# Attention units placed between the projection matmuls of the next group of heads

## The edit

The order of the weight slices becomes v, q, k for heads 0 to 3, then the same for heads 4 to 7, and so on. Unit u of attention needs only one head group and one block; units 0 to 12 get their scores after matmul group 20, 26, 32, 38, 44 and so on to 92. The exponentials of a unit follow in the next and the third group, its transposes four groups later and its product with v five groups later. Units 13 to 15 and the rest of unit 12 come behind the last projection. Inside the projections the matmuls have three PSUM banks (0 to 2), the transposes of q and k one bank (3), and a unit the other four. The units run one at a time there; from unit 12 on two are in flight. A unit's context (float32) is written over the q and k that it has used. The row maximum for quantizing is taken by unit. Other things move too: two context tiles are transposed before the output projection's first part (0 and 1), tile 2 at its head and tiles 3 to 7 after its first five groups; the input tiles for the residual are loaded when the context under them is read; the first rounded slice of the output weights is made after units 13 to 15; half of the 24 mean-of-weights passes beside the projections go to VectorE, where before it was 8 of the 24; the fence and the drains are gone.

```diff
-    qT, kT = tview(32, 16), tview(64, 16)
-    vS = PV(96, 128, 8 * D, BF16).rearrange("p (t f) -> p t f", t=8)
+    vS = [PV(96 + 8 * g, 128, 4096, BF16).rearrange("p (t c) -> p t c", t=8) for g in range(4)]
+    qk = PV(32, 128, 32768, BF16).rearrange("p (b g s h t c) -> p b g s h t c", b=4, g=4, s=2, h=4, t=2)
+    ctx = PV(32, 128, 16384, F32).rearrange("p (b g i c) -> p b g i c", b=4, g=4, i=2)
...
-    ropeQ = [PV(192 + i, 128, 512, BF16) for i in range(2)]
+    qscr = PV(104, 128, 2048, BF16)
+    ropeA, ropeB = PV(187, 128, 512, F32), PV(189, 128, 512, F32)
+    ropeQ = [PV(191 + i, 128, 512, BF16) for i in range(2)]
+    ropeT = pm[3].bitcast(BF16)
+
+    def kind(i):
+        return i // NTC % 3
+
+    def v_no(i):
+        return 8 * (i // 24) + i % NTC
+
+    def rope_no(i):
+        return 16 * (i // 24) + 8 * (kind(i) - 1) + i % NTC
+
+    def base(u):
+        return 24 * (u // 4) + 20 + 6 * (u % 4)
+
+    unit_at = {base(u): u for u in range(13)}
+    def oring(r):
+        return PV((112, 120)[r % 2] if r < 16 else (96, 120)[r % 2], 128, 2048, F32)
...
-    Pb = [PV(128 + 3 * i, 128, 1536, BF16) for i in range(2)]
-    PTb = [PV(134 + 3 * i, 128, 1536, BF16) for i in range(2)]
-    ctx_f = [PV(140 + 8 * i, 128, D, F32) for i in range(4)]
-    ctxq_b = [PV(172 + 4 * i, 128, D, BF16) for i in range(2)]
+    Pb = [PV(184, 128, 1536, BF16), PV(112, 128, 1536, BF16)]
+    PTb = [PV(193, 128, 1536, BF16), PV(115, 128, 1536, BF16)]
+    ctxq_b = [PV(176, 128, D, BF16), PV(187, 128, D, BF16)]
+    mcx = scol(32).rearrange("p (t g) -> p t g", t=8)
+
+    def second(u):
+        return int(u >= 12 and u % 2)
+
+    def at_bank(u):
+        return 0 if second(u) else 4
...
-    wo2 = [PV(o, 128, 8192, BF16) for o in (180, 140, 156, 180)]
+    wo2 = [PV(o, 128, 8192, BF16) for o in (128, 144, 160, 180)]
...
-        e.drain().then_inc(S("end_sp"), 1)
-
-        fence_wait(e, 1)
+        e.wait_ge(S("mean_abs"), 60)
...
-        e.wait_ge(S("at_s"), 16)
+            if r >= 2 and r % 2 == 0:
+                e.wait_ge(S("mean_abs"), 48 + r // 2)
+            elif r >= 2:
+                e.wait_ge(S("dn_part"), r // 2)
+            if r == 16:
+                e.wait_ge(S("at_pv"), 8)
+            e.dma_start(out=oring(r), in_=wo_u[r] if r < 16 else wdn_u[r - 16]).then_inc(S("om_ld%d" % (r % 2)), 16)
         for tc in range(NTC):
+            e.wait_ge(S("ctx_b"), 2 * (tc // 2) + 2)
...
         mean_total(0, pq)
 
-        e.wait_ge(S("tr_cp"), 16)
-        for i in range(96):
-            w, tc = i // NTC, i % NTC
-            if tc == 0:
-                e.wait_ge(S("qk_quant"), 4 * (w + 1))
-            if 4 <= i < 68:
-                e.wait_ge(S("qk_ev"), i - 3)
-            elif i >= 68:
-                e.wait_ge(S("v_ev"), i - 67)
-            for k in range(KD):
-                mm = e.matmul(pm[i % 4][:], actT[:, k, tc, :], wq2[w % 2][:, k * 512:(k + 1) * 512],
-                              start=k == 0, stop=k == KD - 1)
-            mm.then_inc(S("qk_mm"), 1)
-            if 1 <= i <= 64:
-                e.wait_ge(S("ropeQ"), i)
-                e.wait_ge(S("tr_cp"), ntr - 1)
-                transposes(e, ntr % 2, ropeQ[(i - 1) % 2], 4).then_inc(S("tr"), 1)
-                ntr += 1
-            if i == 67:
-                mean_total(1, pq)
-        e.drain().then_inc(S("end_pe"), 1)
-
-        fence_wait(e, 1)
+        def turn_rope(r):
+            e.wait_ge(S("ropeQ"), r + 1)
+            e.wait_ge(S("tr_cp"), 16 + r)
+            for j in range(4):
+                tr = e.transpose(ropeT[:, j * 128:(j + 1) * 128], ropeQ[r % 2][:, j * 128:(j + 1) * 128], identb)
+            tr.then_inc(S("tr"), 1)
 
         def at_scores(u):
-            b, g = u // 4, u % 4
-            t0, t1 = 2 * b, 2 * b + 1
-            if u >= 2:
-                e.wait_ge(S("at_ev"), 2 * (u - 1))
-                n = ctx_turned(u - 2)
-                if n is not None:
-                    e.wait_ge(S("ctx_cp"), 2 * (n + 1))
-            sb = 3 * (u % 2)
...
+            elif u:
+                e.wait_ge(S("at_ev"), 2 * u if u < 13 else 2 * (u - 1))
+            if u == 15:
+                e.wait_ge(S("ctx_cp"), 2)
+            sb = at_bank(u)
             e.matmul(pm[sb][:], identb, mask0.unsqueeze(1).broadcast_to([128, 4, 128]), start=True, stop=False)
...
-        def at_values(u):
-            b, g = u // 4, u % 4
-            sb = 3 * (u % 2)
-            P, PT = Pb[u % 2], PTb[u % 2]
+        def at_turns(u):
+            sb, P = at_bank(u), Pb[second(u)]
             t_p0, t_p1 = pm[sb].bitcast(BF16), pm[sb + 1].bitcast(BF16)
             e.wait_ge(S("at_exp"), 8 * u + 4)
             for h in range(4):
@@ -463,38 +459,72 @@
             for h in range(8):
                 tr = e.transpose(t_p1[:, h * 128:(h + 1) * 128], P[:, 512 + h * 128:512 + (h + 1) * 128], identb)
             tr.then_inc(S("at_tr"), 1)
-            c0, c1 = pm[sb + 2], pm[6 + u % 2]
+
+        def at_values(u):
+            g, b = u // 4, u % 4
+            sb, PT = at_bank(u), PTb[second(u)]
+            c0, c1 = pm[sb + 2], pm[sb + 3]
+            e.wait_ge(S("v_ev"), 8 * g + 2 * b + 2)
+            if u == 6:
+                e.wait_ge(S("isw"), 2)
...
-        at_scores(0)
-        for u in range(16):
+        e.wait_ge(S("tr_cp"), 16)
+        for i in range(96):
+            w, tc = i // NTC, i % NTC
+            if tc == 0:
+                e.wait_ge(S("qk_quant"), 4 * (w + 1))
+            if i >= 3 and kind(i - 3):
+                e.wait_ge(S("qk_ev"), rope_no(i - 3) + 1)
+            elif i >= 3:
+                e.wait_ge(S("v_ev"), v_no(i - 3) + 1)
+            for k in range(KD):
+                mm = e.matmul(pm[i % 3][:], actT[:, k, tc, :], wq2[w % 2][:, k * 512:(k + 1) * 512],
+                              start=k == 0, stop=k == KD - 1)
+            mm.then_inc(S("qk_mm"), 1)
+            if i and kind(i - 1):
+                turn_rope(rope_no(i - 1))
+            if i in unit_at:
+                if unit_at[i] == 6:
+                    e.wait_ge(S("at_ev"), 12)
+                    mean_total(1, pm[7])
+                at_scores(unit_at[i])
+            if i - 4 in unit_at:
+                at_turns(unit_at[i - 4])
+            if i - 5 in unit_at:
+                at_values(unit_at[i - 5])
+        turn_rope(63)
+        for u in range(12, 16):
             if u < 15:
                 at_scores(u + 1)
+            at_turns(u)
             at_values(u)
-            if ctx_turned(u) is not None:
-                turn_ctx(ctx_turned(u), 3 * (u % 2))
+            if u in (13, 14):
+                turn_ctx(u - 13, 4 * (u - 13))
 
...
-                    turn_ctx(t, 2 * (t - 6))
+            if i == 0:
+                turn_ctx(2, 0)
             if tc == 0:
                 e.wait_ge(S("o_quant"), 4 * (w + 1))
             if w == 0:
-                e.wait_ge(S("ctx_cp"), 2 * (tc + 1))
+                e.wait_ge(S("ctx_cp"), max(4, 2 * (tc + 1)))
...
+            if i < 5:
+                turn_ctx(i + 3, 2 if i % 2 == 0 else 0)
             if w == 3 and tc >= 3:
...
+        def at_exp(u, half):
+            sb = at_bank(u)
+            P, bi, rs = Pb[second(u)], biasc[u % 2], rsumc[u % 2]
+            e.wait_ge(S("at_bias"), u + 1)
+            if u == 13:
+                e.wait_ge(S("at_pv"), 24)
+            elif u:
+                e.wait_ge(S("at_tr"), 2 * u if u < 13 else 2 * (u - 1))
+            for h in range(4):
+                if half == 0:
+                    src, dst = pm[sb][:, h * 128:(h + 1) * 128], P[:, h * 128:(h + 1) * 128]
+                else:
+                    src = pm[sb + 1 + h // 2][:, (h % 2) * 256:(h % 2 + 1) * 256]
+                    dst = P[:, 512 + h * 256:512 + (h + 1) * 256]
+                c = 4 * half + h
+                e.activation(out=dst, in_=src, func=AF.Exp, bias=bi[:, c:c + 1], scale=RSC,
+                             accum_out=rs[:, c:c + 1]).then_inc(S("at_exp"), 1)
+
         for i in range(97):
             w, tc = i // NTC, i % NTC
-            if 1 <= i <= 64:
-                j = i - 1
-                e.wait_ge(S("tr"), TR_QK + i)
-                h0 = (j // NTC % 4) * 4
-                e.activation(out=(qT if j < 32 else kT)[:, h0:h0 + 4, j % NTC, :],
-                             in_=ptb[j % 2][:, 0:512].rearrange("p (h c) -> p h c", h=4), func=AF.Copy).then_inc(
+            j = i - 1
+            if i and kind(j):
+                r = rope_no(j)
+                e.wait_ge(S("tr"), TR_QK + r + 1)
+                if r == 0:
+                    e.wait_ge(S("qk_a"), 6)
+                e.activation(out=qk[:, j % NTC // 2, j // 24, kind(j) - 1, :, j % 2, :],
+                             in_=ropeT[:, 0:512].rearrange("p (h c) -> p h c", h=4), func=AF.Copy).then_inc(
                                  S("tr_cp"), 1)
-            elif i > 64:
-                j = i - 1
+            elif i:
                 e.wait_ge(S("qk_mm"), i)
```

(222 more changed lines are left out.)

74 lines of the change are left out of this document (12 added, 62 removed).

## What the kernel has to compute

```python
def attn_part(x):                                  # x: (4, 2048, 2048) after a layernorm
    h = rmsnorm(x, attn_norm_w)
    qkv = bitlinear(h, qkv_w).reshape(B, S, 3, 16, 128)   # 8-bit activations, ternary weights
    q, k, v = qkv[:, :, 0], qkv[:, :, 1], qkv[:, :, 2]    # 16 heads of 128
    q, k = apply_rope(q, cos, sin), apply_rope(k, cos, sin)
    # 8 blocks of 256 tokens in a sequence: each block attends to itself alone, causally
    ctx = softmax(mask(qb @ kb.T * 128 ** -0.5)) @ vb
    x1 = x + bitlinear(ctx, o_w)                   # scale of a token: max |ctx| over all 2048 features
    gate, val = split(rmsnorm(x1, ffn_norm_w) @ ffn_up_w.T)
    return x1 + bitlinear(silu(gate) * val, ffn_down_w)
x = x + attn_part(layernorm(x))
x = x + ternary_ffn(layernorm(x))                  # scales of 64 weights; 2048 -> 2 x 8192 -> 2048
```

## The kernel as it stood

| | before |
|---|---|
| median of 3 runs | 3066.82 us (3063.87 to 3066.95) |
| the profiled execution | 3068.68 us |
| its span, slowest core | 3067.0 us |
| spans of the cores | 3055.4 to 3067.0 us |
| PE busy | 2775.1 us (90%) |
| DVE busy | 1715.1 us (56%) |
| ACT busy | 1686.6 us (55%) |
| projection matmuls, busy (L417) | 344.7 us |

### Profiler output for the unedited kernel

One profiled execution on the slowest core, in us unless ns is written; L12 is line 12 of the kernel. 1 busy time (PEld: TensorE's weight loads), 2 busy tenths in 40 slices (PEclk: granted clock), 3 DMA queues, 4 the chain that ended last, 5 costly groups with the idle time before them and its releaser, 6 DMA issues.

```text
span 3067.0 us, 43250 instructions; the slowest of 8 cores (3055.4 to 3067.0 us)
## 1 busy us (share of the span) xinstructions
PE 2775.1 (90%) x15814; PEld 1403.1 (46%) x15814; DVE 1715.1 (56%) x2382; ACT 1686.6 (55%) x1621; POOL 113.9 (4%) x198
## 2 busy tenths in 40 slices
PE   0039999669999999799989999999999999999999
PEld 0024444444444444344445555555555555555554
DVE  5757760576423112461656666666666666555655
ACT  5678886367411441456656666666666665444443
POOL 0000000000011000010000000000000000000000
PEclk9999999769999999899999999999999999999999
DMA  9977762028299995465533333333333334444442
GB/s 310 332 247 235 246 206 96 15 64 281 42 188 220 224 205 76 130 192 191 204 127 138 133 131 136 138 138 138 132 131 136 138 138 152 165 167 163 161 169 96
DMA packets 79583, 500.83 MB, mean 163 GB/s; under 512 B 10256, under 2 KB 11536, under 8 KB 25872
## 3 DMA queue, kind: packets, MB, share of 16 engines
q1 hardware_dynamic: 53488, 370.14, 35.3%
q0 software_dynamic: 25888, 127.94, 17.1%
HBM read 506.43 MB, written 25.17 MB: 173 GB/s over the span
## 4 chain that ended last, share of the span: by engine, by line
PE 86%; DVE 5%; DMA 5%; issue 3%; ACT 1%; SPq 0%; DVEq 0%; ACTq 0%; POOLq 0%
PE pm L645 29%; PE pm L536 14%; PE pm L700 14%; PE pm L417 11%; PE pm L597 6%; PE pm L576 5%; DMA arena<-wq_u 4%; PE pm L523 4%; DVE arena L998 2%; DVE arena L1001 1%; DVE arena L995 1%; PE pm L386 0%; PE pm L690 0%; PE pm L478 0%; ACT arena L716 0%
## 5 line engine op out<-in xcount | busy, mean ns | idle before, releaser
L998 DVE TENSOR_TENSOR arena<-arena 128x2048 bf16<-128x2048 bf16 (+5 forms) x826 | 877.3, 1069 | 95.5 <-DVE arena L998 45.1
L645 PE MATMUL pm<-arena 128*128 128x512 bf16 x4096 | 910.1, 380 | 4.7 <-DVE arena L1369 2.1
L911 ACT ACTIVATE arena<-arena 128x2048 bf16<-128x2048 f32 x192 | 366.6, 1909 | 558.6 <-DVE arena L998 558.4
L645 PEld LDWEIGHTS pm<-arena 128*128 128x128 bf16 x4096 | 396.5, 98 | 461.8 <-issue 12.0
L700 PE MATMUL pm<-arena 128*128 128x512 bf16 x2048 | 452.5, 379 | 0.2 <-issue 0.2
L536 PE MATMUL pm<-arena 128*128 128x512 bf16 x2048 | 442.6, 379 | 0.0
L998 DVE TENSOR_TENSOR arena<-arena,pm 128x512 f32<-128x512 f32 (+1 forms) x350 | 221.6, 681 | 341.9 <-PE pm L536 337.3
L914 ACT ACTIVATE arena<-arena 128x2048 bf16<-128x2048 f32 x192 | 366.6, 1910 | 63.7 <-PE pm L645 37.1
L417 PE MATMUL pm<-arena 128*128 128x512 bf16 x1536 | 344.7, 381 | 10.1 <-DVE arena L995 10.1
L536 PEld LDWEIGHTS pm<-arena 128*128 128x128 bf16 x2048 | 200.2, 98 | 240.9
L700 PEld LDWEIGHTS pm<-arena 128*128 128x128 bf16 x2048 | 198.4, 98 | 227.6 <-issue 0.9
(11 more groups left out here) (118 smaller groups left out, 1711.6 us busy)
## 6 DMA issues: line engine op xcount, KB each, us to landing
arena<-wgu_u SPq DMA_DIRECT2D x128, 1024.0 KB, 4.8
arena<-wq_u SPq DMA_DIRECT2D x88, 1024.0 KB, 10.7
arena<-wpr_u SPq DMA_DIRECT2D x64, 1024.0 KB, 4.8
arena<-wdn_u SPq DMA_DIRECT2D x56, 1024.0 KB, 7.3
arena<-wup_u POOLq DMA_DIRECT2D x64, 512.0 KB, 7.5
arena<-x POOLq DMA_DIRECT2D x24, 1024.0 KB, 12.8
arena<-wo_u POOLq DMA_DIRECT2D x16, 1024.0 KB, 8.3
arena<-wo_u SPq DMA_DIRECT2D x16, 1024.0 KB, 5.6
```

The costliest lines, as they stand in the source:

```text
L645: mm = e.matmul(pm[o % 5][:], kc(wqg[u % 3])[:, k, :], zT[th][:, k, :, :].rearrange("p t c -> p (t c)"), start=k == 0, stop=k == KD - 1)
L911: e.activation(out=wab[n % 2], in_=stg[n % 2], func=AF.Abs).then_inc(S("tw_abs"), 1)
L998: return e.tensor_tensor(out=out, in0=a, in1=b, op=op)
```

## Timing with the edit

The edit saved 1.5% of the run time.

The changed kernel takes 0.9846 of the time of the kernel before (95% interval 0.9828 to 0.9864): 3066.8 us became about 3020 us by that ratio, 3018.2 us in the profiled execution (3017.33 us in another). The forecast was 3013 us with a range of 2994 to 3036 us.

What follows compares the result with a forecast made beforehand. Projections were taken as bound by TensorE, attention (150 us) by the hand-over between engines. 150 - 32 - 13 - 45 - 6 = 54 us saved gives 3013 us, range 2994 to 3036 us.

Steps and rivals of the forecast that it cites:

- Units inside cost their TensorE time: Projections: each attention unit moved in costs an estimated 2.7 us of TensorE, 32 us for 12.
- Stops of TensorE in the projections: Projections: after two weight slices rounded in a row, then exponentials, a unit's transposes arrive late; 13 us of stalls.
- ScalarE's added work: Projections: ScalarE gets about 4 us a unit on top of a load of 82%.
- The stage behind the projections: Tail after the projections: units 12 to 15, rounding of output weights and three context tiles take some 45 us.
- The output projection: Output projection: six context tiles now turned inside it add 6 us.
- The clock: Attention before the change: granted clock of 0.57 to 0.59; the change keeps the clock up for 12 units.
- The danger named: Projections: scarce banks let late hand-overs stop TensorE, clock 0.57; half so adds 130 us, about 3090 us; slower 0.03.
- the last two terms: Behind the projections: the tail of some 45 us, and 6 us added in the output projection.
- that first term: Projections: 32 us of TensorE for 12 units and 13 us of stalls.

## Review

### Why the prediction was right, and where its terms were off

The main cause of the measured gain is that 12 of the 16 attention units left a stage of their own, in which TensorE waited 61 of 150 us for other engines and ran at a mean clock of 0.67, and went between matmul groups that TensorE had to run anyway. With the same new order and layout but no unit between the matmuls the kernel took 1.0049 (1.0029 to 1.0069) of the time of before, with all twelve 0.9846 (0.9828 to 0.9864). From the first projection matmul to the last of the output projection these two took 630.2 and 567.8 us, and 609.7 us with four units inside: 5.1 to 5.2 us for each unit moved, 62 us for twelve. From that the new order, with the context tiles that it moves, takes back 15 us: with no unit inside these stages took 630.2 us, and in the kernel before 614.8 us. The net is 47 us.

Point by point:

- Units inside cost their TensorE time. Forecast from columns: 2.7 us each, 32 us. Measured in the timeline: 1.31 for scores, 0.67 for transposes, 0.67 for values, 2.65 us, 31.8 us. Right.
- Stops of TensorE in the projections, by exponentials queued behind two weight roundings on ScalarE. Forecast 13 us, for which no row was given; measured 7.2 us in all, 4.5 of them this one (three waits of 1.5 us). The mechanism was right and the size was too large by nearly half: with the exponentials ahead of the roundings these 4.5 us vanished and the projections took 387.5 instead of 390.9 us. The Trainium skill (Perfetto Trace Analysis, section Tensor Engine Instruction (MATMUL, LD_WEIGHTS)) says that ScalarE and VectorE work strictly first in, first out; by that rule, an exponential that is ready waits for both roundings, and the trace agrees with the 4.5 us. ScalarE's added work was 3.3 us a unit (251.97 us busy in the projections with none inside, 291.30 with twelve) where 4 was forecast; and it was no fuller than before, busy 81.97 of 100 us against 73.88 of 90, since the same change gave four more of its mean-of-weights passes to VectorE, which the forecast left out. The projections as a whole grew by 42.4 us where 45 was forecast; with nothing inside but the scores and exponentials of one unit they were already 6.3 us longer than before (354.8 against 348.5 us).
- The stage behind the projections. Forecast 45 us, measured 50.7 us. This is the largest term that was mis-sized. The forecast named the rounding of the output weights and three context tiles as what the last units share the stage with, and gave no row for the size. With one of the two rounding passes left out for the first slice of these weights, 8 us less for ScalarE, the stage took 49.6 to 51.9 us, against 49.8 to 51.8 us in the changed kernel: the weight rounding is not in its chain. What the traces show there, and no run tests, are TensorE's waits of 8.8 us for ScalarE's rounding of the context tiles, and at the end VectorE's row of copies and scalings for these tiles and a clip, some 7 us after the last unit, for which TensorE waited 5.2 us.
- The output projection. Forecast 6 us more, for six context tiles transposed in it; measured 10.2 us more. The count was wrong: five tiles are transposed inside the stage, and the kernel before had two there already, so three were added, at 0.9 us each 2.7 us. That 6 us came as near to the 10.2 as it did was luck. The missed parts are VectorE and the clock. VectorE keeps five context tiles and scales four there beside the residual's first pass (the normalization of its input tiles), and TensorE waited 3.7 us for it. Without that pass the stage took 120.6 and 120.3 us on two cores instead of 125.8 and 126.2 us. The first group also ran at a reduced clock: 5.25 us for 16 matmuls instead of 3.62.
- The clock. The forecast had the clock of attention at 0.57 to 0.59, from two stretches of 20 us. The mean of the whole stage was 0.67, and 1.00 in the projections with units between them. With useless matmuls in the waits of the kernel before, the clock was 0.90 and attention took 142 to 144 us instead of 147 to 150 us. So the clock explains at least 5 to 8 us of what attention costs in a stage of its own; how much more it would be without the 41 us of the added matmuls themselves stays open. The 5.1 us that each moved unit gains hold both, the waits that it no longer has and the clock.
- The danger named, three banks and one for transposes making every late hand-over stop TensorE and lower its clock, did not come: the granted clock was 1.00 through all the projections, and the waits of TensorE were 7.2 of 390.9 us. Its price of about 3090 us was not the sum of its own terms either: with 130 us in place of the 13 us of stops, 150 - 32 - 130 - 45 - 6 is 63 us lost, 3130 us.

In sum 150.2 us less 42.4, 50.7 and 10.2 us leaves 47 us, against 54 forecast. The errors in the last two terms, 5.7 and 4.2 us, were partly made good by 2.6 us in the first, and that first term itself holds 5.8 us of stops that did not come, against 1.3 us for the scores of a thirteenth unit and some 2 us of unknown source that the forecast lacked. That the total came so near is in part luck.

### What to carry to other kernels

Where a stage is bound by the way from engine to engine, price its units twice: by the stage's length over their number, and by their own work on the engine that is the bottleneck next door; the difference (here 8.1 against 3.0 us) is what each unit moved is worth. Then price what is pushed out of the stage as well: three more context tiles to transpose, and VectorE's work on them, came to lie in an output projection that had no waits, and with the reduced clock at its head took back 10 us. Look at what else stands in an engine's order before the work that the next engine waits for: the exponentials moved ahead of the weight roundings in ScalarE's order gave 3.4 us.

### What the runs showed of the hardware that was not expected

- Work that nobody needs made a stage shorter: with 192 added matmuls of 512 columns in the waits of attention the granted clock rose from 0.67 to 0.90, and the stage took 142.0 to 144.4 us on the eight cores, against 147.4 to 150.2 us in the kernel before. The Trainium skill (TensorE: Matmul & The Clock Gate, section What's actually happening) says that the throttled clock is the default state, which activity releases; the trace agrees, with 1.00 where TensorE is busy 98 of 100 us, 0.67 in attention at 59% busy and 0.90 with the added matmuls at 76%.
- A long wait costs more than its own length: the first group of the output projection took 5.25 us after a wait of 5.17 us, and 5.96 us after a wait of 6.18 us in the kernel with no units inside, where a group at full clock takes 3.62 us. In the kernel before, TensorE waited only 1.25 us there and the first 64 matmuls took 13.97 us, full clock, though the attention before them had run at a mean of 0.67.
